# Sixteen heads planned anew: whole-pair exponentials, and column sums of two engines joined by a transfer

### What does this kernel compute?

```python
def attn(x, w_qkv, w_o):
    q, k, v = split(einsum('bsh,hf->bsf', x, w_qkv))       # 16 heads of 128
    scores = einsum('bhqd,bhkd->bhqk', q, k) / sqrt(128)
    probs = softmax(scores, axis=-1)
    values = einsum('bhqk,bhkd->bhkd', probs, v)           # column sums of probs times v
    return einsum('bsf,fh->bsh', values, w_o)

def ffn(x, w1, b1, w2, b2):                                # bit_quant: ternary times 1, from mean |w|
    h = gelu(einsum('bsd,fd->bsf', x, bit_quant(w1)) + b1, approximate=False)
    return einsum('bsf,df->bsd', h, bit_quant(w2)) + b2

x = x + layernorm(attn(layernorm(x), w_qkv, w_o))
x = x + layernorm(ffn(layernorm(x), w1, b1, w2, b2))
```

### What was edited?

- Exponentials: two per row tile, of 1024 columns each, in place of two of 512 and one of 1024. The pair's end releases both its banks.
- Column sums: after GpSimd's last add of a head (but the last head), one more accumulating DMA adds `pool_sum` to `dma_sum`; TensorE no longer sums `pool_sum` by itself in those heads.
- The slots of the other products on TensorE, the place of ScalarE's copies and scalings, and VectorE's order are new. ScalarE scales unit 0 after row tile 2, before the column sums, and no more after them. VectorE's sum and reciprocal of a pair of units are two steps that can stand apart.
- GpSimd splits the key weights after scaling its second unit, not at the head's start. SyncE issues the turn of the column row ahead of the key weights.
- Quantisation: 14 pieces of at most 296 columns, one in each head from 1 to 14, in place of one of 512 and 14 of 256.

```diff
@@ -43,7 +43,8 @@
     FFN_PIECES = HC * DFF // BANK
 
 
-    QP = BANK // 2
+    PIECES = HEADS // 2 - 1
+    PIECE = -(-HC * DFF // PIECES // 8) * 8
     CHUNK = 2 * P
     CHUNKS = TOKENS // CHUNK
 
@@ -51,7 +52,7 @@
     PAIRS = 3
     SUM_SLOT = 3
     BUFS = 7
-    EXPS = 3
+    EXPS = 2
 
     BY_ACT = [0, 2, 4, 6, 8, 10, 12]
     BY_DMA = [1, 3, 5, 7, 9, 11, 13]
@@ -74,6 +76,9 @@
 
     def buffer(h, u):
         return (UNITS * h + u) % BUFS
+
+    def piece_columns(i):
+        return i * PIECE, min(PIECE, HC * DFF - i * PIECE)
 
     def sums_of_pair(h, u):
         return (UNITS * h + u) // 2 + 1
@@ -360,29 +366,26 @@
             for h in range(1, HEADS):
                 if h < LAST:
                     query_weights(h + 1)
+                if h > 1:
+                    turn_columns(h - 2)
                 if h < LAST - 1:
                     key_weights(h + 2)
                 value_output_weights(h)
-                if h > 1:
-                    turn_columns(h - 2)
                 if h == 1:
                     sp.wait_ge(abs_done, 2 * FFN_PIECES)
-                    raw_weights(1, 0, BANK, 0)
-                    raw_weights(0, 0, QP, 0)
-                elif h < LAST:
-                    m, i = h % 2, h // 2
-                    raw_weights(m, QP * (i + m), QP, i)
+                if h < LAST:
+                    raw_weights(h % 2, (h - 1) // 2)
...
@@ -506,34 +511,41 @@
...
+            def add_sums(h):
+                pool.wait_ge(pool_added, ADDS * (h + 1))
+                pool.wait_ge(dma_added, 16 * (DMA_ADDS * (h + 1) - 1))
+                pool.dma_start(dma_sum[:, :], pool_sum[:, :], accum_op=ALU.add).then_inc(dma_added, 16)
...
-                if h < LAST - 1:
-
-                    need(pool, k_ready, 4 * h + 4)
-                    split_keys(h + 2)
-
                 need(pool, v_ready, 4 * h - 4)
                 need(pool, y_ready, YS * (h - 1))
                 split_value_output(h)
+
+            def later_weights(h):
+                if h < LAST - 1:
+
+                    need(pool, k_ready, 4 * h + 4)
+                    split_keys(h + 2)
...
+                if 0 < h < LAST:
+                    quantise(h)
                 for u in by_dma(h):
                     scale_unit(h, u)
+                    if u == BY_DMA[1]:
+                        later_weights(h)
                     if u != BY_DMA[0]:
                         add_by_dma(h, u)
                         add_scaled(h, u - 1)
+                if h < LAST:
+                    add_sums(h)
...
@@ -664,11 +676,9 @@
                     pe.wait_ge(c_row_done, h)
                 else:
 
-                    n, of_pair = divmod(2 * UNITS * h + 2 * r + j - (2 if r == SUM_SLOT + 1 else 3), 2)
-                    if of_pair == 0:
-                        need(pe, exp_done, EXPS * n + bank % 2 + 1)
-                    elif bank % 2 == 0:
-                        need(pe, exp_done, EXPS * n + 3)
+                    of_pair = 2 * UNITS * h + 2 * r + j - (2 if r == SUM_SLOT + 1 else 3)
+                    if bank % 2 == 0:
+                        need(pe, exp_done, of_pair + 1)
                 if bank == 0 and r % 4 == 0:
                     pe.wait_ge(q_lo_done, 4 * h + r // 4 + 1)
                 if r == 0:
@@ -702,7 +712,6 @@
                 pe.wait_ge(exp_done, EXPS * (UNITS * (h + 1) + SUM_SLOT))
                 sum_unit(h, 14, sum_bank, True).then_inc(c_added, 1)
                 sum_unit(h, 15, sum_bank, False).then_inc(c_added, 1)
-                sum_pool_adds(h, sum_bank, False)
                 sum_dma_adds(h, sum_bank, False, True)
 
             def rows_of_output(bank, h, y):
@@ -753,41 +762,40 @@
...
-                if r == 3 and bank == 0:
+                if r == 3 and bank == 1:
                     keys(h + 1, 1) if after else last_values(0)
                 if r == SUM_SLOT and bank == 3 and inner:
                     column_sums(h - 1)
-                if r == 4 and bank == 3:
+                if r == 5 and bank == 0:
                     queries(h, 2)
                 if r == 6 and bank == 1 and inner:
                     output(h - 1, 0)
+                if r == 6 and bank == 3 and inner:
                     output(h - 1, 1)
-                if r == 6 and bank == 3 and inner:
+                if r == 7 and bank == 1 and inner:
                     values(h - 1, 1)
-                if r == 7 and bank == 3:
+                if r == 8 and bank == 1:
                     keys(h + 1, 2) if after else last_values(1)
-                if r == 8 and bank == 1 and inner:
+                if r == 9 and bank == 1 and inner:
                     output(h - 1, 2)
-                if r == 9 and bank == 0 and inner:
                     output(h - 1, 3)
-                if r == 10 and bank == 0:
+                if r == 9 and bank == 3:
                     queries(h, 3)
                 if r == 11 and bank == 1 and inner:
                     values(h - 1, 2)
-                if r == 12 and bank == 0:
+                if r == 12 and bank == 1:
                     keys(h + 1, 3) if after else last_values(2)
-                if r == 12 and bank == 3:
+                if r == 13 and bank == 1:
                     if inner:
                         output(h - 1, 4)
+                        output(h - 1, 5)
                     else:
 
                         bank_free("t", 0, 0)
                         pe.wait_ge(abs_done, 2 * FFN_PIECES + 2)
                         pe.matmul(product_space("t", 0, 0)[:, 0:2], ones[:, :], abs_sum[:, :], start=True, stop=True)\
                             .then_inc(scale_ready, 1)
-                if r == 13 and bank == 1 and inner:
-                    output(h - 1, 5)
-                if r == 14 and bank == 0:
+                if r == 13 and bank == 3:
                     queries(h + 1, 0) if after else last_values(3)
                 if r == 14 and bank == 3 and inner:
...
@@ -983,25 +991,20 @@
...
             def exp_pair(h, r, j):
                 if j == 0:
                     act.wait_ge(max_ready, UNITS * h + r + 1)
                     buffer_free(h, r)
-                for bank in range(2 - 2 * j):
-                    act.activation(probs[:, buffer(h, r), bank * BANK:(bank + 1) * BANK], score_bank(r, bank), ACT.Exp,
-                                   bias=negmax[:, r % 2:r % 2 + 1], scale=1.0,
-                                   accum_out=rowsum[:, r % 4, bank:bank + 1]).then_inc(exp_done, 1)
-                if j == 1:
-                    act.activation(probs[:, buffer(h, r), PAIR:2 * PAIR], score_pair(r, 1), ACT.Exp,
-                                   bias=negmax[:, r % 2:r % 2 + 1], scale=1.0,
-                                   accum_out=rowsum[:, r % 4, 2:3]).then_inc(exp_done, 1)
+                act.activation(probs[:, buffer(h, r), j * PAIR:(j + 1) * PAIR], score_pair(r, j), ACT.Exp,
+                               bias=negmax[:, r % 2:r % 2 + 1], scale=1.0,
+                               accum_out=rowsum[:, r % 4, j:j + 1]).then_inc(exp_done, 1)
 
             def scale_unit(h, u):
                 act.wait_ge(rinv_ready, sums_of_pair(h, u))
                 if u == BY_ACT[0]:
-                    need(act, pool_sum_read, h)
+                    need(act, dma_added, 16 * DMA_ADDS * h)
                 rows = probs[:, buffer(h, u), :]
                 act.activation(rows if u else pool_sum[:, :], rows, ACT.Copy,
                                scale=rinv[:, u % RING:u % RING + 1]).then_inc(act_scaled, 1)
@@ -1020,42 +1023,48 @@
...
+                product("q", h, 1)
                 for r in range(UNITS):
-                    if r == 0:
-                        product("q", h, 1)
-                    if r == 1 and after:
+                    exp_pair(h, r, 0)
+                    if r == 11 and inner:
+                        product("v", h - 1, 2)
+                    if r == 12:
+                        scale_unit(h, 10)
+                    exp_pair(h, r, 1)
+                    if r == 0 and after:
                         product("k", h + 1, 0)
-                    if r == 2 and inner:
+                    if r == 1 and inner:
                         product("v", h - 1, 0)
-                    exp_pair(h, r, 0)
-                    if r == 6 and inner:
-                        product("v", h - 1, 1)
-                    if r == 11:
-                        product("k", h + 1, 3) if after else last_values(2)
-                    exp_pair(h, r, 1)
-                    if r == 3 and h == 0:
+                    if r == 2:
                         scale_unit(h, 0)
-                    if r == 3 and inner:
-                        scale_unit(h, 0)
-                        copy_row(h - 1, sum_bank)
                     if r == 3:
                         product("k", h + 1, 1) if after else last_values(0)
+                    if r == 3 and inner:
+                        copy_row(h - 1, sum_bank)
                     if r == 3:
```

(165 more changed lines are left out.)

7 lines of the change are left out of this document (removed).

### What does the profiler show before the change?

The page is one execution under the profiler, slowest core; times in us unless marked ns, Lnnn a source line. Parts: engine busy times, 40 slices in busy tenths (PEclk is TensorE's granted clock), DMA queues, the critical chain, the costliest instruction groups (busy, mean ns, idle before and its releaser), DMA issues.

```text
span 1289.8 us, 18861 instructions
## 1 busy us (share of the span) xinstructions
PE 1251.0 (97%) x6362; PEld 988.5 (77%) x6362; DVE 1065.7 (83%) x2261; ACT 1019.2 (79%) x1985; POOL 992.1 (77%) x625
## 2 busy tenths in 40 slices
PE   6899999999999999999999999999999999997997
PEld 5667878778787878787787878787877877786997
DVE  6887878788787878787888878787888888787896
ACT  5887888888888879888888888798888888884442
POOL 5489998788787878888887878788887868482554
PEclk9999999999999999999999999999999999998999
DMA  3473645455463546364554635453645536463000
GB/s 115 94 156 75 131 102 119 91 103 115 89 122 81 118 87 124 73 127 91 103 115 82 127 78 116 95 119 70 131 91 103 106 75 131 108 139 115 9 26 33
DMA packets 70103, 128.46 MB, mean 100 GB/s; under 512 B 34748, under 2 KB 55100, under 8 KB 57336
## 3 DMA queue, kind: packets, MB, share of 16 engines
q0 software_dynamic: 14944, 103.82, 39.2%
q1 hardware_dynamic: 55064, 23.46, 7.1%
HBM read 21.23 MB, written 6.41 MB: 21 GB/s over the span
## 4 chain that ended last, share of the span: by engine, by line
PE 73%; ACT 13%; DVE 8%; issue 4%; POOL 1%; DMA 0%; SPq 0%; POOLq 0%; ACTq 0%; DVEq 0%
PE ps_s L585 46%; PE ps_x L585 26%; DVE qmax L1204 4%; ACT probs L993 4%; ACT probs L997 3%; ACT probs L1006 3%; ACT pool_sum L1006 2%; DVE v_lo L1153 1%; DVE acc L1367 1%; ACT v_hi L935 1%; POOL rstd L421 1%; ACT c_row L1015 1%; DVE stats L1104 1%; DMA acc<-in_x 0%; POOL hid_lo L558 0%
## 5 line engine op out<-in xcount | busy, mean ns | idle before, releaser
L1204 DVE TENSOR_REDUCE qmax<-ps_s 128x1 f32<-128x512 f32 x1024 | 684.6, 686 | 147.2 <-PE ps_s L585 144.7
L993 ACT ACTIVATE probs<-ps_s,negmax 128x512 f32<-128x512 f32 x512 | 348.8, 691 | 168.3 <-DVE negmax L1208 168.3
L507 POOL TENSOR_TENSOR pool_sum<-probs,pool_sum 128x2048 f32<-128x2048 f32 x95 | 446.9, 4704 | 35.0 <-ACT probs L1006 34.8
L585 PE MATMUL ps_s<-k_hi,q_hi 128*128 128x512 f32 x1024 | 413.1, 403 | 8.1 <-ACT probs L993 5.0
L585 PE MATMUL ps_s<-k_lo,q_hi 128*128 128x512 f32 x1024 | 400.4, 391 | 0.0
L585 PE MATMUL ps_s<-k_hi,q_lo 128*128 128x512 f32 x1024 | 399.9, 391 | 0.0
L997 ACT ACTIVATE probs<-ps_s,negmax 128x1024 f32<-128x1024 f32 x256 | 288.4, 1126 | 0.0
L585 PEld LDWEIGHTS ps_s<-k_hi,q_hi 128*128 128x128 f32 x1024 | 192.2, 188 | 95.1 <-ACT probs L997 34.3
L493 POOL TENSOR_SCALAR probs<-probs,rinv 128x2048 f32<-128x2048 f32 x95 | 192.5, 2026 | 72.4 <-DVE rinv L1218 71.7
L585 PEld LDWEIGHTS ps_s<-k_hi,q_lo 128*128 128x128 f32 x1024 | 192.3, 188 | 41.8
L585 PEld LDWEIGHTS ps_s<-k_lo,q_hi 128*128 128x128 f32 x1024 | 192.7, 188 | 30.6
(11 more groups left out here) (183 smaller groups left out, 2044.5 us busy)
## 6 DMA issues: line engine op xcount, KB each, us to landing
dma_sum<-probs POOLq DMA_DIRECT2D x95, 1024.0 KB, 7.1
w_quantised<-quantised POOLq DMA_DIRECT2D x14, 256.0 KB, 2.7
ffn_raw<-in_w SPq DMA_DIRECT2D x9, 256.0 KB, 3.9
wq_raw<-in_w_qk SPq DMA_DIRECT2D x16, 128.0 KB, 2.5
wk_raw<-in_w_qk SPq DMA_DIRECT2D x16, 128.0 KB, 2.5
wv_raw<-in_w_v SPq DMA_DIRECT2D x16, 128.0 KB, 2.0
wo_raw<-in_w_o SPq DMA_DIRECT2D x16, 128.0 KB, 2.0
ffn_raw<-in_w SPq DMA_DIRECT2D x14, 128.0 KB, 3.2
```

Of the source, the lines that this page charges most:

```text
L507: pool.tensor_tensor(pool_sum[:, :], probs[:, buffer(h, u), :], pool_sum[:, :], ALU.add).then_inc(pool_added, 1)
L585: ins = pe.matmul(ps, a, b, start=first and i == 0, stop=last and i == n - 1)
L993: act.activation(probs[:, buffer(h, r), bank * BANK:(bank + 1) * BANK], score_bank(r, bank), ACT.Exp, bias=negmax[:, r % 2:r % 2 + 1], sca ...
L1204: dve.tensor_reduce(qmax[:, r % 2, bank:bank + 1], score_bank(r, bank), AX_X, ALU.max).then_inc(qmax_done, 1)
```

### What were the times without the change?

| what | before |
|---|---|
| time, median of 3 runs | 1290.67 us (1290.53 to 1291.59) |
| profiled execution: its time, its span | 1291.9 us, 1289.8 us |
| PE, PEld busy | 1251.0 us (97%), 988.5 us (77%) |
| DVE, ACT, POOL busy | 1065.7 us (83%), 1019.2 us (79%), 992.1 us (77%) |
| chain that ended last, by engine | PE 73%; ACT 13%; DVE 8%; issue 4%; POOL 1% |
| TensorE clock, of full speed | 0.997 |
| DMA queue q0, software_dynamic | 103.82 MB, 39.2% of 16 engines' span |

### What was expected?

The prediction took TensorE to bound the kernel where the change acts. From 1290.7 us it took 12.9 us for dropped column-sum groups and 14 us for shorter waits, giving 1264 us, between 1251 and 1279.

### Did it help?

New time over old: 0.9833, so faster.

The changed kernel takes 1269.85 us (median of 4 runs, 1269.23 to 1271.69), against 1291.13 us before: ratio 0.9833, 95% interval 0.9821 to 0.9845. The forecast was 1264 us, in 1251 to 1279.

The account below looks back on a forecast made before the run.

Parts of the forecast that it names:

- TensorE bounds the kernel, and what leaves its queue moves the end: Middle heads: TensorE busy 70.90 of 71.15 us, so only work leaving its queue, or its short waits, changes the time.
- 15 x 0.86 = 12.9 us: Column sums: one group of one-column matmuls dropped in each of 15 heads, 0.86 us each, saves 12.9 us.
- About 14 us of shorter waits: Score matmuls: of 34.3 us that weight loads waited for a row tile's last exponential, about 14 us go.
- Whole pairs: less ScalarE time, but a bank held longer: Exponentials per row tile: 1126 ns replaces 691 + 691, 0.26 us less of ScalarE, but the first bank frees later.
- The joined sum has 2 to 3 us to spare: Before the column sums: joined sum lands near 606 us, needed near 609, so the added transfer fits.
- The last head and the feed-forward stage keep their length: End of the kernel: the last head and the feed-forward stage take as long as before.
- Slack on GpSimd: GpSimd in each head: later key-weight split and pieces about a seventh wider fit into 13 us of slack.
- The forecast's 26.9 us: Whole kernel: the total saving forecast, 12.9 us from dropped column-sum groups and 14 us from shorter waits.

### Why was the prediction right, and which of its steps missed?

**The main cause.** The kernel got 21.3 us faster (0.9833) because TensorE's time per middle head fell from 71.14 to 69.53 us: 0.86 us by one group of column sums less, 0.75 us by shorter waits. The group could go because one more transfer per head adds `pool_sum` to `dma_sum` (the join), so that TensorE sums one array less. But the join paid only together with another part of the change: ScalarE's scaling of unit 0, 2.0 us long, moved ahead of the column sums. With the join alone on the kernel before, the time was 1296.42 us against 1292.2 (ratio 1.0034). With the early scaling of unit 0 and the equal pieces added it was 1278.84 us (0.9897). With only the early scaling taken out of the changed kernel it was 1283.10 us (0.9935), as slow as with that scaling late and TensorE summing `pool_sum` by itself (1283.60 us). With the join alone, ScalarE worked without a gap for 7.2 us behind the start of the column sums (exponentials of row tile 3, a scaling of 2.03, two copies, a scaling of 2.04), and TensorE's next free pair hung on the exponentials after them. A shorter group of sums only made TensorE wait 0.77 us there. In the changed kernel with the scaling late, TensorE waited 0.69 us for the copy of the column sums, which stood behind that scaling. Moving one scaling ahead of the sums opened that queue. By the program, the join is what allows the move: `pool_sum` may then be overwritten when its transfer has landed, not only when TensorE has summed it; no kernel moved the scaling without the join. Together with the equal pieces the two are worth 0.85 us per head (71.14 to 70.29 us). The other 0.76 us (to 69.53 us) came with the new slots and orders, which were not tried one by one; that they did it is read from where the waits vanished.

**TensorE bounds the kernel, and what leaves its queue moves the end: half right.** The bound held, 1.9 us of waits in a head of 71.14 us before the change. But the step "15 x 0.86 = 12.9 us" took a saving on the busiest engine as a saving of time. The number was right in the changed kernel (its column sums are 0.86 us shorter in each head); alone it was worth 0.03 us of head. It missed that the ScalarE queue right behind the sums was all but as long as TensorE's: of 0.86 us less work, 0.77 us came back as one wait. The forecast did name the early scaling, but counted it among the shorter waits. That the scaling which the 12.9 us needed stood in the same change made the number come out, and that much was luck. The Trainium skill ("Perfetto Trace Analysis", section "Identifying the Most-Contended Engine") says that TensorE's busy share is no good measure of its headroom. This case agrees. The window of a head with the join alone, busy us of PE, PEld, DVE, ACT and POOL:

```profile
540.71:611.87 71.16, 70.29 (x337) 55.12 (x336) 59.44 (x125) 59.74 (x116) 59.63 (x38) 1.00 0.59 119
```

TensorE counts 70.29 of 71.16 us busy, while the distances between matmul starts show 2.7 us of waits. The busy time shows 0.9 us of them.

**About 14 us of shorter waits: the right mechanism, mis-sized.** The forecast estimated that 14 us would go out of 34.3 us in which weight loads waited for exponentials. After the change that row stood at 34.5 us, so it was the wrong row to size them by. By the starts of the matmuls a head waited 1.91 us before and 1.17 after: 0.75 us, 10.4 us over 14 heads. The new plan took away 240 ns at row tiles 8 and 9, 240 at row tile 10, 120 each at row tiles 11 and 14 and 460 at row tiles 5 and 6, and gave back some 460 at row tiles 6 and 7, 280 of them where only a short product of 0.71 us stands between two score banks. The wait of 382 ns for the low part of the last values, in row tile 15, is unchanged.

**Whole pairs: less ScalarE time, but a bank held longer. Both held, but the saving shortened no wait that can be measured.** The forecast counted 0.26 us less of ScalarE per row tile among what shortens the waits; tried alone on the kernel before, they brought 0.22 us (59.68 to 56.19 us in a head of 16 row tiles). On the old slots alone whole pairs made the kernel a little slower, 1295.90 us (ratio 1.0027). Taken out of the changed kernel they made no difference that can be measured (0.9822 against 0.9833).

**The joined sum has 2 to 3 us to spare: near for TensorE, the reader named, and wrong for the one that comes first.** In the changed kernel the joined sum lands 6.9 to 8.2 us after its issue. TensorE's group starts 2.7 to 4.3 us after that in 12 of 15 heads. ScalarE's scaling of unit 0, moved early, overwrites `pool_sum` and so needs the landing too, and starts 0.2 to 1.8 us after it in 12 heads; in the other three ScalarE waited. In the head at 735 us it waited 2.11 us, and the head is 71.47 us long, 1.9 more than the others. The timeline of the changed kernel there:

```profile
729.35 0.85 POOL L517 DMA_DIRECT2D dma_sum<-pool_sum  x1 [3.70 <-DMA dma_sum<-probs]
...
736.83 2.00 ACT L1009 ACTIVATE pool_sum<-probs,rinv 128x2048 f32<-128x2048 f32 x1 [2.11 <-DMA dma_sum<-pool_sum]
```

GpSimd had waited 3.70 us for the landing of its own last transfer before it could issue the join. The Trainium skill ("DMA: Bandwidth & Descriptors", section "Rules for kernel authors") asks for such a wait: an accumulating DMA reads its destination and writes it later, so another write in between is lost. Every kernel here waits, so no run shows what would happen without it. The cost shows: in the changed kernel GpSimd idled 35.6 us over 15 heads before these issues.

**"The last head and the feed-forward stage keep their length": missed in the profiled execution.** From the last head's column sums to the end it took 131.27 us after and 128.83 before, with the same 904 matmuls. Between the two stages TensorE's granted clock was 0.50 (1.2 GHz) for 13.7 us, in stretches of 10.2 and 3.4 us, against 6.8 us before. In both kernels TensorE had been busy for 10.7 us between those column sums and the fall, which came 14.2 us after them (15.0 before). With the scaling of unit 0 put back, this part took 128.85 us and the clock was at half for 6.8 us. Matmul for matmul, that kernel and the changed one start within 0.02 us of each other up to the first stretch. Behind it they are 0.9 to 1.2 us apart, behind the second 2.4 us, and it stays so to the end. So the clock took the 2.4 us in that execution, which was the slowest of the four. Whether the others had it isn't shown: the kernel before took 1292.02 us both at a mean clock of 0.993 and at 0.997. Nor is it shown that the change lengthens the stretch: the kernel before with whole pairs alone had one of 10.2 us too.

**Slack on GpSimd, and equal pieces.** The forecast put the wider pieces into slack, and that held: GpSimd is 60.14 us busy of 69.58. It took no account of what they are good for beside the join: with the join and 768 columns to quantise in head 1, the joined sum came 4.3 us late there and the head took 76.31 us; with equal pieces, and the scaling moved as well, 70.25 us.

**The sum.** The profiled spans differ by 20.2 us: 1.65 us before the first column sums (which began at 108.7 to 110.3 us in the eight traces, at 108.7 with the join alone and at 110.1 in the changed kernel with three exponentials, so this part follows no edit), 19.4 us over 14 periods from column sums to column sums, 1.6 us in the last head, less 2.4 us at the end. The 14 periods would have brought 14 x 1.61 = 22.5 us; 0.8 us were lost in head 1 and 2.2 us in two heads with a late joined sum. The forecast's 26.9 us were 12.9 us that came as forecast only together with the moved scaling, and 14 us of waits of which 10.4 came in 14 heads, with no loss allowed for.

### What carries over to other kernels?

Before a saving on the busiest engine is counted, follow the engine that hands it buffers through the next few microseconds: if its queue has no gap there, the saving turns into a wait, and the work to move is that engine's. An edit that loses alone (here the join) can win together with one that it makes possible (here the early scaling), so cost them as a pair. For the slack of an added transfer, list every reader of what it touches, the one that overwrites its source included, and take the earliest.

### What did the runs show of the hardware?

- A busy TensorE in the profile hides waits: 2.7 us of waits in a head of 71.16 us counted as 0.9 us idle. Starts of matmuls show them: 227 ns apart for 512 columns at full clock and 118 ns for 256. The Trainium skill ("TensorE: Matmul & The Clock Gate", section "Back-to-back issue gap") has about 216 ns for an isolated matmul of 512 columns and 131 ns sustained in a stream with weight loads; this stream, with a weight load before each matmul, ran at 227 ns at full clock where nothing held it up, and the measurement decides.
- Accumulating transfers of 128 x 2048 float32 inside the core's memory landed 7.0 us after their issue in the median (`probs` to `dma_sum`, in the changed kernel), and one took 14.1 us. The joined sum behind them took 6.9 to 8.2 us, and GpSimd idled 1.8 to 3.7 us before each of its issues until the transfer before had landed.
- Between the stages, TensorE's clock fell to half 12.6 to 15.5 us after the last column sums, with 10.7 us of TensorE's work done in that time in each of the eight traces. It stayed there for 6.8 us in five and for 10.2 us in three. From those sums to the end of the kernel it took 128.8 to 129.1 us in the five, and 129.3, 129.7 and 131.3 us in the three (the last had 3.4 us more at half clock).
